# A graph-attention kernel: a third tile under the second mask, the low part of the values on GpSimd, eleven activations per head, and another order of the front

### Which function is being tuned?

```python
seq = (x @ W_seq).reshape(N, H, DH)
score1 = einsum('nhd,d->hn', seq, a1); score2 = einsum('nhd,d->hn', seq, a2)
scores = leaky_relu(score1[:, :, None] + score2[:, None, :], 0.2) + (1 - adj) * MASK_VAL
hidden = einsum('hij,jhd->ihd', softmax(scores), seq).reshape(N, 512)
x = layernorm(x + elu(hidden @ W_out + b_out))
S = (adj + adj.T) * 0.5 + I;  S = dinv[:, None] * S * dinv[None, :]
x = layernorm(x + (adj @ S) @ x)
```

### Which lines change?

- COMP is 3: a third tile's complement goes to a piece of `room` (`third`); the scaled scores `steepb` move onto `bcol`.
- For heads 2 to 15 GpSimd, after VectorE's high part, subtracts it and scales the rest to the low part; the factor 1/VLOW goes into the exponentials `vv`. VectorE's line 742 remains for head 1 alone.
- ScalarE compares 11 tiles in every head after the first (before: 11 and 12), and also 2 of head 0's 16.
- W_seq is loaded to `others`, `Nm` and `S8` instead of a row buffer, so the second row of scores is loaded earlier, from SyncE's queue, as is the first; the write of the scores to DRAM moves to that queue too. ScalarE's order in the front changes.
- Six instead of four pieces of `S8` are issued in the front; the last block of `S8` is cleared and takes both adjacencies by DMA (34 pieces). W_out is loaded in four parts, one after the other.

```diff
@@ -15,10 +15,12 @@
 GC = 2 * VC
 IW = GC
 WIDE = IPB - 1
-NACTS = (11, 12)
-COMP = 2
-FRONT_PIECES = 4
+NACTS = (11, 11)
+COMP = 3
+FRONT_PIECES = 6
+PIECES = 2 * NB + 2
 PER_HEAD = 2
+NACT0 = 2
 NACT1 = 14
 LOW = 2.0 ** 11
...
@@ -108,14 +110,16 @@
         spare = room[:, VN:]
         Rl = room[:, 2 * VN:2 * VN + 2 * NB * C].bitcast(fp32).rearrange("p (b c) -> p b c", b=NB)
         pick = room[:, 4608:5120].rearrange("p (c n) -> p c n", c=4)
-        steepb = room[:, 5312:5824].bitcast(fp32).rearrange("p (b h) -> p b h", b=NB)
+        steepb = bcol
+        third = room[:, 5280:5280 + N // 2].bitcast(u8)
         fill = spare[:, 0:N // 2].bitcast(u8).rearrange("p (c n) -> p c n", c=NG)
         sums16 = spare[:, N // 2:N // 2 + CH]
         wab = spare[:, N:N + 256].bitcast(fp32).rearrange("p (k n) -> p k n", k=KB)
         a12 = spare[:, N + 256:N + 384].bitcast(fp32).rearrange("p (s n) -> p s n", s=2)
 
         xT = seq[:, :, :, :].rearrange("p b h c -> p b (h c)")[:, :, 0:D].rearrange("p b (k i) -> p b k i", k=KB)
-        W = rows[:, 1, :].rearrange("p (k n) -> p k n", k=KB)
+        W = [others[:, 0, :].bitcast(fp32), others[:, 1, :].bitcast(fp32),
+             Nm[:, :, :].rearrange("p b c -> p (b c)")[:, 0:D], S8[:, NB - 1, :].bitcast(fp32)]
         wtmp = big[:, 32 * K:48 * K].bitcast(fp32).rearrange("p (s k n) -> p s k n", s=2, k=KB)
         abrow = big[:, 48 * K:50 * K].bitcast(fp32)
...
@@ -275,19 +284,32 @@
         @block.sync
         def _(sp):
             for k in range(KB):
-                sp.dma_start(W[:, k, :], w_seq[k * P:(k + 1) * P, :]).then_inc(w_in[k], 16)
+                sp.dma_start(W[k], w_seq[k * P:(k + 1) * P, :]).then_inc(w_in[k], 16)
             sp.dma_start(a12[:, 0, :], a1.rearrange("(o d) -> o d", o=1).broadcast_to((P, DH))).then_inc(a12_in, 16)
             sp.dma_start(a12[:, 1, :], a2.rearrange("(o d) -> o d", o=1).broadcast_to((P, DH))).then_inc(a12_in, 16)
             for q in range(4, len(XCUTS) - 1):
                 load_x(sp, q)
+
+            def first_rows(h):
+
+                for q in range(RQ):
+                    at = slice(q * (N // RQ), (q + 1) * (N // RQ))
+                    sp.dma_start(rows[:, h, at], a_dram[h:h + 1, at].broadcast_to((P, N // RQ))).then_inc(rows_in[h], 16)
+
             for b in range(NB):
                 if b >= NST:
                     sp.wait_ge(near_ok, b - NST + 1)
                 sp.dma_start(stage[:, b % NST, :], near_v[b]).then_inc(adj_in[b % NST], 16)
-            sp.wait_ge(seq_mm, NB)
-            for q in range(RQ):
-                at = slice(q * (N // RQ), (q + 1) * (N // RQ))
-                sp.dma_start(rows[:, 1, at], a_dram[1:2, at].broadcast_to((P, N // RQ))).then_inc(rows_in[1], 16)
+                if b == 7:
+                    sp.wait_ge(abrow_ok, 1)
+                    for c in range(4):
+                        sp.dma_start(a_dram[:, c * CH:(c + 1) * CH], abrow[2 * H * c:2 * H * c + H, :])\
+                          .then_inc(arow_out, 16)
+                if b == 8:
+                    sp.wait_ge(arow_out, 64)
+                    first_rows(0)
+                if b == 11:
+                    first_rows(1)
             for h in range(H - 2):
                 if h == 0:
                     sp.wait_ge(first_masked, NG)
@@ -300,7 +322,11 @@
                     sp.dma_start(rows[:, h % 2, at], a_dram[h + 2:h + 3, at].broadcast_to((P, N // RQ)))\
                       .then_inc(rows_in[h % 2], 16)
             sp.wait_ge(group_done, NG * H)
-            sp.dma_start(WO, w_out.rearrange("(k p) n -> p k n", p=P)).then_inc(wo_in, 16)
+            for k in range(KB):
+                if k:
+                    sp.wait_ge(wo_in, 16 * k)
+                sp.dma_start(WO[:, k, :], w_out[k * P:(k + 1) * P, :]).then_inc(wo_in, 16)
+            sp.wait_ge(wo_in, 16 * KB)
             sp.dma_start(bias, b_out.rearrange("(o d) -> o d", o=1).broadcast_to((P, D))).then_inc(bias_in, 16)
             sp.wait_ge(group_done, NG * (H + 1))
...
@@ -362,24 +388,45 @@
 
             def piece(n):
 
-                b, c = n // 2, n % 2
+                last = n - 2 * (NB - 1)
+                b, c = min(n // 2, NB - 1), n % 2
+                side = near_v if last in (0, 1) else adj_v
                 at = slice(c * (N // 2), (c + 1) * (N // 2))
-                pool.wait_ge(s_half, b + 1)
+                if last < 0:
+                    pool.wait_ge(s_half, b + 1)
+                else:
+                    pool.wait_ge(s_zero, 1)
                 if n:
                     pool.wait_ge(s_both, 16 * n)
-                pool.dma_start(S8[:, b, at], adj_v[b][:, at], accum_op=ALU.add).then_inc(s_both, 16)
+                pool.dma_start(S8[:, b, at], side[b][:, at], accum_op=ALU.add).then_inc(s_both, 16)
 
             def weighted(h):
 
-                pool.wait_ge(vals_ok, h + 1)
+                if h == 2:
+                    pool.wait_ge(small_ok, 1)
+                else:
+                    pool.wait_ge(late_vals, h - 2)
                 pool.tensor_tensor(Wt[:, :, :, :], seq[:, :, h:h + 1, :].broadcast_to((P, NB, 2, C)),
                                    vv[:, :, :, h:h + 1].rearrange("p k b o -> p b k o").broadcast_to((P, NB, 2, C)),
                                    ALU.mult).then_inc(ahead_ok, 1)
 
             for n in range(FRONT_PIECES):
                 piece(n)
+            pool.wait_ge(seq_mm, NB)
+            pool.memset(S8[:, NB - 1, :].bitcast(fp32), 0.0).then_inc(s_zero, 1)
+            def late_values(h):
+
+                flat = Wt[:, :, :, :].rearrange("p b k c -> p b (k c)")
+                pool.wait_ge(high_ok, h + 2)
+                pool.tensor_tensor(flat, flat, vals[:, h % 2, :, 0:VC], ALU.subtract).then_inc(less_high, 1)
+                pool.wait_ge(less_high, h - 1)
+                pool.tensor_scalar(vals[:, h % 2, :, VC:GC], flat, VLOW, None, ALU.mult).then_inc(late_vals, 1)
+
+            weighted(2)
             for h in range(2, H):
-                weighted(h)
+                late_values(h)
+                if h + 1 < H:
+                    weighted(h + 1)
                 for n in range(PER_HEAD):
                     piece(FRONT_PIECES + PER_HEAD * (h - 2) + n)
...
@@ -448,16 +495,10 @@
             act.activation(abrow, pb[AB_BANK][:, :], ACT.Copy).then_inc(abrow_ok, 1)
             seq_out(0)
             seq_out(1)
-            act.wait_ge(abrow_ok, 1)
-            for c in range(4):
-                act.dma_start(a_dram[:, c * CH:(c + 1) * CH], abrow[2 * H * c:2 * H * c + H, :]).then_inc(arow_out, 16)
-            for b in range(2, 7):
+            for b in range(2, 6):
                 seq_out(b)
-            act.wait_ge(arow_out, 64)
-            for q in range(RQ):
-                at = slice(q * (N // RQ), (q + 1) * (N // RQ))
-                act.dma_start(rows[:, 0, at], a_dram[0:1, at].broadcast_to((P, N // RQ))).then_inc(rows_in[0], 16)
             near(4)
+            seq_out(6)
             near(5)
             seq_out(7)
             act.wait_ge(e_in, 1)
@@ -465,8 +506,8 @@
             act.activation(vv[:, 0, :, :], bcol[:, :, :], ACT.Exp, scale=ALPHA).then_inc(e_ok, 1)
             act.activation(up[:, :, :], Wt[:, :, 0, 0:H], ACT.Exp, scale=ALPHA - 1.0).then_inc(e_ok, 1)
             near(6)
+            seq_out(8)
             near(7)
-            seq_out(8)
             near(8)
             seq_out(9)
             near(9)
@@ -488,7 +529,11 @@
                 act.activation(fill[:, c, :], pb[S_BANK + c][:, :], ACT.Relu, bias=adj8[:, 0:1],
                                scale=STEEP).then_inc(fill_ok, 1)
             seq_out(14)
+            act.wait_ge(rows_in[0], 16 * RQ)
+            act.wait_ge(steep_ok, 1)
+            compare(1, 0, 0)
             seq_out(15)
+            compare(1, 1, 0)
             act.wait_ge(near_ok, NB)
 
...
@@ -673,21 +717,24 @@
             less_max()
             half_sums(0, 4)
             dve.wait_ge(e_ok, 3)
+            dve.tensor_scalar(steepb[:, :, :], negb[:, :, :], -STEEP, None, ALU.mult).then_inc(steep_ok, 1)
             for kind, sign in ((0, -1.0), (1, 1.0)):
                 dve.tensor_scalar(vv[:, kind, :, :], vv[:, kind, :, :], sign * VSCALE * VLOW, None,
                                   ALU.mult).then_inc(scal_ok, 1)
             dve.wait_ge(rows_in[0], 16 * RQ)
-            whole_rows(0, NB)
+            whole_rows(NACT0, NB)
             half_sums(4, 12)
             last_values(0)
-            half_sums(12, NB)
-            dve.wait_ge(s_half, NB)
+            half_sums(12, NB - 1)
+            dve.wait_ge(s_half, NB - 1)
+            dve.wait_ge(near_ok, NB)
             filled(0)
             filled(1)
             last_values(1)
             filled(2)
             filled(3)
-            dve.wait_ge(dve_cmp, NB)
+            dve.wait_ge(act_masked, NACT0)
+            dve.wait_ge(dve_cmp, NB - NACT0)
             for c in range(NG):
                 first_cut(c)
...
@@ -703,10 +750,10 @@
```

(54 more changed lines are left out.)

### What does the profiler show before the change?

How to read it: one execution, slowest core, us unless ns; L and a number is a source line. 1 busy time by engine, 2 the same in 40 slices (tenths; PEclk the granted TensorE clock), 3 DMA queues, 4 the chain that set the end, 5 groups by cost and what they waited for, 6 DMA issues and landing times.

```text
span 744.4 us, 23703 instructions
## 1 busy us (share of the span) xinstructions
PE 724.1 (97%) x10788; PEld 531.2 (71%) x10788; DVE 534.5 (72%) x763; ACT 464.8 (62%) x382; POOL 161.6 (22%) x189
## 2 busy tenths in 40 slices
PE   9988997999999999999999989999999999999997
PEld 4433797999999999999999986444444444444443
DVE  2259998899999999999999973899443223334434
ACT  0678399999999999999999902677331111000000
POOL 3039144221232221222221000455200000111101
PEclk9999999999999999999999999999999999999999
DMA  8976552333443333443333011222000000010111
GB/s 307 419 273 253 79 81 65 52 61 57 62 73 68 45 67 58 61 74 68 51 61 46 4 73 30 69 60 71 1 1 0 1 1 0 18 54 29 44 43 42
DMA packets 24786, 54.36 MB, mean 73 GB/s; under 512 B 2864, under 2 KB 7216, under 8 KB 22640
## 3 DMA queue, kind: packets, MB, share of 16 engines
q1 hardware_dynamic: 18288, 45.39, 17.9%
q0 software_dynamic: 4608, 4.20, 10.0%
q10 hardware_dynamic: 1792, 3.28, 1.3%
HBM read 61.11 MB, written 4.33 MB: 88 GB/s over the span
## 4 chain that ended last, share of the span: by engine, by line
PE 88%; ACT 6%; DMA 3%; issue 1%; DVE 0%; ACTq 0%; SPq 0%; POOL 0%; POOLq 0%; DVEq 0%
PE pb L1190 29%; PE pb L1133 20%; PE pb L1075 14%; PE pb L1160 7%; PE pb L989 4%; PE pb L1139 4%; PE pb L1141 4%; ACT big L430 3%; ACT adjT L420 2%; PE pb L1118 2%; PE pb L1136 2%; DMA rows<-a_rows 1%; DMA big<-in_adj_turned 1%; DMA a_rows<-big 1%; PE pb L1155 1%
## 5 line engine op out<-in xcount | busy, mean ns | idle before, releaser
L430 ACT ACTIVATE big<-rows,room 128x2048 int8<-128x2048 f32 x175 | 333.0, 2005 | 8.9 <-DMA rows<-a_rows 8.9
L1133 PE MATMUL pb<-room,big 128*128 128x132 f16 x2712 | 177.3, 221 | 0.0
L1133 PEld LDWEIGHTS pb<-room,big 128*128 128x128 fp8e4 x2712 | 161.3, 97 | 0.0
L627 DVE TENSOR_TENSOR big<-big,adjT 128x512 uint32<-128x512 uint32 (+1 forms) x200 | 150.9, 796 | 12.6 <-ACT big L430 12.4
L1075 PE MATMUL pb<-room,adjT 128*128 128x66 f16 x3616 | 119.0, 195 | 3.4 <-issue 3.4
L1075 PEld LDWEIGHTS pb<-room,adjT 128*128 128x128 fp8e4 x3616 | 116.9, 98 | 3.6 <-issue 3.6
L1190 PE MATMUL pb<-big,S 128*128 128x512 f16 x512 | 110.7, 379 | 0.0
L1190 PE MATMUL pb<-big,adjT 128*128 128x512 f16 x496 | 107.2, 379 | 0.0
L622 DVE TENSOR_SCALAR big<-rows,negb 128x2048 uint8<-128x2048 f32 x81 | 103.4, 1291 | 0.0
L1190 PEld LDWEIGHTS pb<-big,S 128*128 128x128 fp8e4 x512 | 50.1, 98 | 60.7 <-issue 0.6
L1190 PEld LDWEIGHTS pb<-big,adjT 128*128 128x128 fp8e4 x496 | 48.5, 98 | 58.5
(11 more groups left out here) (132 smaller groups left out, 747.0 us busy)
## 6 DMA issues: line engine op xcount, KB each, us to landing
big<-in_adj_turned SPq DMA_DIRECT2D x16, 1024.0 KB, 7.8
rows<-a_rows SPq DMA_DIRECT2D x60, 256.0 KB, 3.3
S<-in_adj POOLq DMA_DIRECT2D x32, 128.0 KB, 5.8
room<-in_x SPq DMA_DIRECT2D x16, 256.0 KB, 2.6
out<-room SPq DMA_DIRECT2D x15, 256.0 KB, 2.0
seq<-in_x_turned SPq DMA_DIRECT2D x2, 1024.0 KB, 13.5
rows<-in_L_gnn_W_seq SPq DMA_DIRECT2D x4, 256.0 KB, 4.6
seq<-in_x_turned ACTq DMA_DIRECT2D x1, 1024.0 KB, 13.0
```

Of the source, the lines that this page charges most:

```text
L430: act.activation(masks[:, slot, t, :].bitcast(i8), rows[:, 1 - slot, :], ACT.Relu, bias=steepb[:, t, bass.ds(h, 1)], scale=STEEP).then_inc ...
L627: dve.tensor_tensor(m, m, adjT[:, t0:t1, :].bitcast(u32), ALU.bitwise_and).then_inc(masked, t1 - t0)
L1133: last = pe.matmul(bank[:, at:at + GC], mask.bitcast(fp8), vals[:, k, jb, 0:GC], start=False, stop=stop, skip_group_check=True)
```

### What were the times without the change?

| | |
|---|---|
| median of 3 runs | 747.2 us (746.17 to 747.2) |
| profiled execution | 746.21 us, span 744.4 us, granted TensorE clock 0.998 |
| busy, whole span | PE 724.1 (97%), DVE 534.5 (72%), ACT 464.8 (62%), POOL 161.6 (22%) |
| 60 to 90 us | PE 26.30, DVE 29.50, ACT 15.20, POOL 15.23 of 30 |
| 90 to 110 us | PE 20.00, DVE 19.93, ACT 20.00, POOL 8.18 of 20 |
| 110 to 145 us | PE 31.11, DVE 29.88, ACT 35.00, POOL 11.76 of 35 |
| 145 to 285 us | PE 140.00, DVE 136.22, ACT 140.00, POOL 33.80 of 140 |
| 285 to 425 us | PE 140.00, DVE 134.88, ACT 138.61, POOL 26.17 of 140 |

### What was expected?

TensorE was taken to set the pace in the heads, every 22.77 us, with ScalarE and VectorE close behind. Savings of 4.5 us (heads) and 5.5 us (front) made 10 off 747.2; predicted 737.5 us, range 733.5 to 742.

### What happened to the run time?

Run time went up by 1.8%.

The changed kernel takes 760.71 us (760.0 to 762.76, four runs), where the kernel before took 746.68 us on the same chip: ratio 1.0185, interval 1.015 to 1.022. It is slower by 14 us. The profiled execution has a span of 761.0 us.

What follows compares the result with a forecast made beforehand.

Steps and rivals of the forecast that it cites:

- TensorE's saving: In the heads: third masked tile and wide blocks save about 0.35 us a head, 5.2 us over 15 heads; 4.5 taken.
- VectorE's work does not grow, near 22.1 us: In the heads: VectorE loses 1.25 us, gains 0.6 and 0.64; no net change, near 22.1 us in a 22.4 us head.
- GpSimd's new operations, some 2 us each, fit into its idle time: In the heads: two new operations, each like its present product, fit GpSimd's idle time; low part wanted only a head later.
- the way to the other side: GpSimd's operations held up by VectorE's, or slowing them: heads 0.7 us longer, 10 us in all, 752 us; slower 0.04.
- The front: Before the heads: early row load and two compares taken from VectorE remove most of TensorE's 3.9 us wait; 5.5 us counted.
- ScalarE's wait for the second row of scores: At the front: ScalarE waits 8.9 us before comparing for head 1; loading the row early was to help.
- head 0 would start 2 us earlier: At the front: two compares (2 x 1.28 us) taken from VectorE before the first cuts start head 0 some 2 us earlier.

### Why was the prediction wrong?

It said 737.5 us, faster by 10 (its own terms, 747.2 less 10, give 737.2), and the kernel became slower by 14 us (760.7 us, ratio 1.0185).

**The main cause.** In the changed kernel GpSimd holds up VectorE by 2.6 us in every head, which makes VectorE, with heads of 24.19 us, the engine that sets the pace instead of TensorE with 22.77. With GpSimd's subtraction and scaling left out, and VectorE's list the same instruction for instruction, a head of VectorE took 21.55 us and the kernel 740.9 us, where the kernel before took 745.3 us on the same chip. Twelve of the distances between heads grew from 22.77 to 24.19 us, which makes 17.0 us; less the 3.3 us that the new front alone gave, that is an estimate of 13.7 us, near the 14.0 measured.

By the larger part it is not the new operations themselves that hold. With only the scaling left out VectorE's head was 23.36 us, so 23.36 - 21.55 = 1.8 us come from GpSimd's old product for the next head, which the two new operations push from a stretch in which VectorE works on PSUM into its compares and cuts in SBUF. With the product put first again, and the subtraction left out, the head was 22.36 us and the kernel took 741.9 us: the scaling costs 22.36 - 21.55 = 0.8 us. The two add up: 21.55 + 1.8 + 0.8 = 24.2 us.

The Trainium skill, in "SBUF — State Buffer", section "Who interferes with whom", says that VectorE and GpSimd share one pair of ports, that an operation of VectorE in a two-port mode, or with two SBUF inputs while GpSimd's reads SBUF, needs it, and that the later one blocks until the other is done. The product's case agrees: a compare begun 0.29 us into a product of 2.25 us ended 1.08 us behind its end, where a free one takes 1.28, and cuts, with two SBUF inputs, were held too (2.51 us instead of 0.68), while operations that read PSUM were not (0.71 us beside the product as without it). That the compare, with one SBUF input, runs in a two-port mode is not shown by any trace. The scaling's case differs from the words: its span of 3.5 us ended 1 us after the compare it held had ended, and within that 1 us VectorE began two cuts that took, together, the 1.28 us of free ones; so the measured hold of 0.8 us counts here, not the scaling's length.

**TensorE's saving: right.** A third tile under the second mask was to save 0.35 us a head. With the low part left out, TensorE's heads came every 22.43 us instead of 22.77, and every 22.43 with the product put first.

**"VectorE's work does not grow, near 22.1 us": the step that failed.** The sum took 1.25 us away and added 1.24, and left out what the same instructions cost when GpSimd runs beside them: 2.64 us a head. The list itself did not grow. With the front alone changed, VectorE's heads took 21.05 and 22.3 us in turn until it had caught up with TensorE, 21.7 on average; with the third tile, eleven activations and no low part at all they took 21.55 us, with the holds 24.19. (So 22.1 us was 0.4 too high as the level of the work.) Even without GpSimd's part the change had little to win: with the low part put back on VectorE the third tile and the half compare made VectorE's head 22.89 us, 1.2 more than 21.7 and above TensorE's 22.77 of before, and the kernel took 745.5 us, where the front alone gave 742.1.

**"GpSimd's new operations, some 2 us each, fit into its idle time": true of GpSimd, and beside the point.** They took 2.5 and 3.5 us, and the low part came in time. But GpSimd's idle time is not all alike: the product's old place, beside VectorE's PSUM work, was what had kept it nearly free, and the step did not ask where it would go. The prediction did name operations of GpSimd slowing VectorE's, or held up by them, as the way to the other side, with heads longer by 0.7 us and a chance of 0.04 for slower; the measured heads were 24.19 - 22.77 = 1.42 us longer.

**The front: 5.5 us forecast, 3.3 us measured, and not for the reasons given.** With the front alone the kernel took 742.1 us instead of 745.3. ScalarE's wait for the second row of scores, 8.9 us, did go. But the rows and their wait now stand in the queue of the adjacency tiles. The last tile was converted at 72.2 us, not at 70.3; TensorE waited 8.3 us for it, and then did four matmuls of the projection in 3.4 us that took 2.0 before, with a granted clock of 0.65 of full speed from 70 to 80 us. So VectorE made the first cuts of head 0 at 90.0 instead of 85.7 us, and TensorE reached the masks of head 1 at 118.2 us in the changed kernel and 116.0 with the front alone, against 116.2 before. How late depends on the execution as well: seven kernels with the new front, one trace each, had the first cuts at 87.5 to 90.9 us and the masks of head 1 at 115.7 to 119.1. But all seven had the first cuts later than the 85.7 of the one trace before, so that head 0 would start 2 us earlier was wrong. What the front did gain lies behind that point: from the first cuts to the masks of head 1 it took 28.2 us in the changed kernel and 27.2 with the front alone, against 30.5 before. The later first cuts (4.2 and 3.1 us) took that away again. Two of the measured 3.3 us answer to an unexplained pause of TensorE in the profile of the kernel before (1.96 us, at 435 us), which may be chance. What made the front alone faster stays open.

**The ledger**, by medians: the front -3.3 us (745.3 to 742.1), the third tile and eleven activations +3.5 (to 745.5), the low part moved to GpSimd +13.6 (to 745.3 x 1.0185 = 759.1). The first two are small: each median's ratio to the kernel before is known to 0.3%, about 2 us.

### What carries over to other kernels?

Where VectorE runs close behind the pace, the price of an operation moved to GpSimd is not GpSimd's idle time but what VectorE does in those microseconds: beside PSUM work it was nearly free, beside SBUF work it cost 0.8 and 1.8 us. Check also which old operation of GpSimd is pushed back, and what it will then run beside. A saving on the engine that sets the pace is worth only the distance to the next one, here 0.5 us a head: 22.77 for TensorE against 22.2 to 22.3 for VectorE with its waits for ScalarE.

### What was not expected of the hardware?

- One compare of 128x2048 takes 1.28 us on VectorE and took 3.07 us beside a GpSimd product of 2.02 us; a cut of 128x512 words took 2.51 instead of 0.68 us. Changing which of the two kinds stands there changed next to nothing in the loss (compares beside scaling and product 0.80 and 1.79, cuts 0.86 and 1.83 us).
- GpSimd's scaling from 32 to 16 bits took 3.47 us for 1056 elements a partition, more than its product of two tensors of that size (2.02 us), yet held VectorE less, 0.8 us. Two cuts, with two SBUF inputs, that VectorE began within its span took the 1.28 us of free ones. Why its hold is shorter than its span wasn't tried.
- It goes the other way too: the product took 2.25, 2.31 and 2.42 us instead of 2.02 when it began while VectorE's multiplication of two SBUF tensors had 0.37, 0.43 and 0.53 us left (with the scaling left out, with the low part left out, and with the product first). The scaling began in the same way, with 0.46 us left, so a part of its 3.47 us may be such a wait.
